# Relation scores in a four-layer graph network: one-hot rows made on ScalarE, summed by VectorE in PSUM

**Profile.** One profiled execution on the slowest core, in us unless ns is written; L12 is line 12 of the kernel. 1 busy time (PEld: TensorE's weight loads), 2 busy tenths in 40 slices (PEclk: granted clock), 3 DMA queues, 4 the chain that ended last, 5 costly groups with the idle time before them and its releaser, 6 DMA issues.

```text
span 9932.5 us, 177577 instructions
## 1 busy us (share of the span) xinstructions
PE 7686.7 (77%) x39475; PEld 6071.9 (61%) x39475; DVE 8136.9 (82%) x24716; ACT 5907.6 (59%) x18248; POOL 6764.0 (68%) x7572
## 2 busy tenths in 40 slices
PE   4444445555799998888889999888888888848998
PEld 3333444444477777766667777666666666636775
DVE  7776666666888887999978888788888888899999
ACT  6777777777977773111100006588888888846665
POOL 0377777777088887666657777666666666649994
PEclk8555565555899999999999999755555555667666
DMA  2222222222688888777766662322222222210000
GB/s 53 52 54 53 52 53 53 53 53 53 220 240 242 238 238 270 270 278 264 265 225 237 243 237 79 85 49 49 50 50 50 49 49 49 49 27 1 1 1 27
DMA packets 533201, 1157.64 MB, mean 117 GB/s; under 512 B 148671, under 2 KB 400003, under 8 KB 511823
## 3 DMA queue, kind: packets, MB, share of 16 engines
q0 software_dynamic: 244944, 483.52, 20.3%
q10 hardware_dynamic: 22752, 517.02, 13.2%
q1 hardware_dynamic: 264478, 145.75, 5.6%
HBM read 892.96 MB, written 259.26 MB: 116 GB/s over the span
## 4 chain that ended last, share of the span: by engine, by line
DVE 30%; PE 21%; POOL 17%; issue 14%; ACT 12%; DVEq 2%; DMA 2%; SPq 1%; ACTq 0%; POOLq 0%
POOL onehot L2199 9%; PE banks L1428 7%; PE banks L2056 4%; POOL step_data L1464 4%; ACT banks L1190 3%; DVE banks L1726 3%; DVE keys L1486 3%; POOL gather_ring L1464 3%; PE banks L2066 2%; PE banks L1054 2%; DVE keys L1114 2%; ACT onehot L1043 2%; DVE keys L1123 2%; ACT onehot L1041 2%; DVE keys L2036 2%
## 5 line engine op out<-in xcount | busy, mean ns | idle before, releaser
L1029 POOL DMA_INDIRECT gather_ring<-mean_rows,step_data x1660 | 1597.5, 962 | 743.9 <-issue 317.2
L1054 PE MATMUL banks<-gather_ring,onehot 128*128 128x130 f32 x3320 | 958.8, 450 | 1120.8 <-DVE arena L1087 916.3
L1428 PE MATMUL banks<-arena 128*128 128x384 bf16 x8428 | 1617.6, 332 | 29.5 <-DMA arena<-split_out 26.6
L1428 PE MATMUL banks<-arena,keys 128*128 128x384 bf16 x8330 | 1579.2, 329 | 10.2 <-DMA arena<-split_im 10.2
L1054 PEld LDWEIGHTS banks<-gather_ring,onehot 128*128 128x128 f32 x3320 | 791.1, 300 | 1283.9 <-issue 1001.7
L1428 PEld LDWEIGHTS banks<-arena 128*128 128x128 bf16 x8428 | 1167.8, 139 | 295.3 <-issue 61.4
L1428 PEld LDWEIGHTS banks<-arena,keys 128*128 128x128 bf16 x8330 | 1149.2, 138 | 258.3 <-issue 28.3
L1464 POOL DMA_INDIRECT step_data<-hidden,window_idx x888 | 1002.9, 1129 | 391.4 <-issue 252.1
L1757 POOL DMA_INDIRECT step_data<-next_rows,window_idx x992 | 942.9, 951 | 402.4 <-issue 290.6
L1980 POOL DMA_INDIRECT gather_ring<-attention_rows,step_data x834 | 786.7, 943 | 416.3 <-PE banks L2056 271.2
L1980 POOL DMA_INDIRECT keys<-attention_rows,step_data x826 | 779.2, 943 | 387.2 <-PE banks L2056 286.9
(11 more groups left out here) (311 smaller groups left out, 19099.9 us busy)
## 6 DMA issues: line engine op xcount, KB each, us to landing
keys<-count_rows ACTq DMA_DIRECT2D x50, 3136.0 KB
arena<-count_rows ACTq DMA_DIRECT2D x50, 3136.0 KB
count_rows<-arena ACTq DMA_DIRECT2D x26, 3136.0 KB
count_rows<-keys ACTq DMA_DIRECT2D x26, 3136.0 KB
gather_ring<-mean_rows,step_data POOLq DMA_INDIRECT x1660
step_data<-next_rows,window_idx POOLq DMA_INDIRECT x992
step_data<-hidden,window_idx POOLq DMA_INDIRECT x888
gather_ring<-attention_rows,step_data POOLq DMA_INDIRECT x834
```

Of the source, the lines that this page charges most:

```text
L1029: e.indirect_dma_start(ring_at(rings.slot(name, i), SUM_COLS, SUMS - 1), None, rows, bass.IndirectOffsetOnAxis(src_idx[:, i:i + 1], 0), bo ...
L1054: e.matmul(pass_bank[i % N_SUM_BANKS][:, 0:SUMS], onehot[:, i % STEP_SLOTS, :], ring_at(rings.slot(name, i), SUM_COLS, SUMS), start=True, ...
L1428: m = e.matmul(pass_bank[n % 2][:, 0:SPLIT_COLS], counts[t % 2][:, :, h], split[:, h, :], start=(h == 0), stop=(h == NODE_TILES - 1))
```

**Starting point.**

- median of 3 runs: 9930.99 us (9929.73 to 9936.26)
- profiled execution: 9934.95 us, span 9932.5 us
- TensorE busy: 7686.7 us (77%)
- VectorE busy: 8136.9 us (82%)
- ScalarE busy: 5907.6 us (59%)
- GpSimd busy: 6764.0 us (68%)
- relations on VectorE: 3894 to 5948 us of the span, 200 x 2 operations

**Reference program.**

```python
x = _layernorm(x + L0(x, src, dst)); x = _layernorm(x + L1(x, edge_index))   # mean; two complex layers
# L2: attention over the edges
Ws, Wd, Wr = jnp.split(attn_fc_w, 3, axis=1)
a = hs @ Ws.T + h[dst] @ Wd.T + emb_rel[etype] @ Wr.T       # 200 relations
e = jax.nn.leaky_relu((a @ attn_fc2_w.T)[:, 0], 0.01)       # then softmax by dst, weighted sum
x = _layernorm(x + L2(...)); x = _layernorm(x + L3(...))
```

**Modification.** ScalarE now makes the one-hot row of a relation (1660 columns, bf16) in two passes: |number - type|, then relu(1 - that). It is woven into ScalarE's two loops, eight steps ahead of VectorE's use. Two buffers are taken in turn, so ScalarE may be up to two relations ahead. VectorE does one operation for a relation, sum = one-hot * score + sum, with the sum in PSUM, and copies the sum to SBUF at the end. The numbers of relations from 128 on come from a new small table.

```diff
-EARLY_RELATIONS = 70
+EARLY_RELATIONS, REL_LAG = 70, 8
...
+    iota_rest = sb("iota_rest", [P, RELATIONS - P])
...
-    picked = banks[:, 2 * BANK_WORDS:2 * BANK_WORDS + STEPS]
+    score_sum = banks[:, 2 * BANK_WORDS:2 * BANK_WORDS + STEPS]
+    type_hot = [keys_all[:, i * (STEPS // 2):(i + 1) * (STEPS // 2)].bitcast(BF16) for i in range(2)]
...
+        own().tensor_scalar(iota_rest[:, :], row_int[:, 0:RELATIONS - P], float(P), None, ALU.add).then_inc(n.sem, n.up())
...
         e.wait_ge(counted, ROUND)
-        own().memset(edge_score, 0.0).then_inc(n.sem, n.up())
         for r in range(RELATIONS):
-            own().tensor_scalar(picked, edge_type[:, 0:STEPS], float(r), rel_score[:, r:r + 1], ALU.is_equal,
-                                ALU.mult).then_inc(n.sem, n.up())
-            own().tensor_tensor(edge_score, edge_score, picked, ALU.add).then_inc(n.sem, n.up())
-            yield
+            hot, score = type_hot[r % 2], rel_score[:, r:r + 1]
+            e.wait_ge(rel_near, r + 1)
+            if r == 0:
+                e.tensor_scalar(score_sum, hot, score, None, ALU.mult).then_inc(n.sem, n.up())
+            else:
+                own().scalar_tensor_tensor(score_sum, hot, score, score_sum, ALU.mult, ALU.add).then_inc(n.sem, n.up())
+            yield
+        own().tensor_copy(edge_score, score_sum).then_inc(n.sem, n.up())
         mark["rel_end"] = n.n
+
+    def rel_scalar(e):
+
+        e.wait_ge(built, ROUND)
+        for r in range(RELATIONS):
+            hot, number = type_hot[r % 2], iota_row[:, r:r + 1] if r < P else iota_rest[:, r - P:r - P + 1]
+            if r >= 2:
+                e.wait_ge(rel_steps.sem, r - 1)
+            e.activation(hot, edge_type[:, 0:STEPS], ACT.Abs, bias=number, scale=-1.0).then_inc(rel_far)
+            e.wait_ge(rel_far, r + 1)
+            e.activation(hot, hot, ACT.Relu, bias=ones[:, 0:1], scale=-1.0).then_inc(rel_near)
+            yield
...
-        weave(window2_vector(e), relations, ROUND - 2 * HOT_AHEAD, RELATIONS - EARLY_RELATIONS)
+        weave(window2_vector(e), relations, ROUND - 2 * HOT_AHEAD, RELATIONS - EARLY_RELATIONS, REL_LAG)
...
-        for _ in first_scalar(e):
-            pass
-        window2_scalar(e)
+        types = rel_scalar(e)
+        weave(first_scalar(e), itertools.islice(types, EARLY_RELATIONS), 2 * ROUND + DENSE_LEAD - REL_LAG, EARLY_RELATIONS,
+              ROUND + DENSE_LEAD + GROUPS - REL_LAG)
+        weave(window2_scalar(e), types, ROUND - 2 * HOT_AHEAD - REL_LAG, RELATIONS - EARLY_RELATIONS)
```

More of the change, by code:

```diff
@@ L490, in program @@
     rel_steps = Tally(sem("relation_score_steps"))
+    rel_far = sem("relation_distances_made")
+    rel_near = sem("relation_onehots_made")
     hist_high = sem("source_high_onehots")
```

**Outcome.** The edit saved 1.7% of the run time.

The changed kernel takes 9762.74 us (median of 4 runs, 9758.88 to 9767.37); the kernel before takes 9933.62 us beside it (4 runs). The ratio is 0.9828, 95% interval 0.9811 to 0.9845: 171 us or 1.7% faster.

A forecast was written before the change was run, and what follows sets the result against it. VectorE was taken to bound the first part; in the second TensorE was busy 272.04 of 300 us, waiting for VectorE's norm. Gains of 100 and 5 us sum to 105 us, so 9826 us, range 9770 to 9900.

The forecast's parts named there:

- The costs: Per relation: VectorE's 1.94 + 1.88 us become one operation of 1.95 us; ScalarE gains two passes of some 1.55 us.
- The second dense pass (70 relations): Until about 5010 us: 130 us leave VectorE's path, some is lost to ScalarE's blocks and gathers; 100 us gained.
- The third step: In the second dense pass: TensorE can give back no more than its idle 155 us.
- The third pass (130 relations): After about 5010 us: at most 75.8 us of norm wait, most given back behind ScalarE's blocks; 5 us gained.
- The way to the other side: ScalarE's in-order blocks cost about 2 us at each of 145 tile ends beyond savings, ending near 9960 us; slower 0.06.

**Why the prediction named the right way and too small a gain.**

**What the change did.** The kernel became 171 us faster (ratio 0.9828, 0.9811 to 0.9845) because VectorE got rid of one of two 1.9 us operations for each of 200 relations, in a stretch where TensorE waited for VectorE. The second dense pass, with 70 of the relations, became 124.5 us shorter and the third, with 130, 50.2 us. In the second pass it is mostly the load that counts: with the two old operations merely woven as two steps it became 25 us shorter. In the third it is the length of VectorE's undivided block: the same weaving gave 51 us there. With the one-hot passes of ScalarE left out of the changed kernel, it took 9753.88 us against 9762.74 us, so VectorE's relief is the whole of the gain, and ScalarE's new work takes some 10 us off it. Put the other way round, with ScalarE's passes there and VectorE's load kept as it was by an extra pass, it took 9980.59 us, 46 us more than before.

**The costs were right on VectorE and slightly low on ScalarE.** I estimated 1.95 us for the multiply-and-add and 1.55 us for a ScalarE pass; they took 1.943 us and 1.67 to 1.68 us. I had scaled from a 2048-column pass of 1.889 us. That pass is a plain copy without a bias operand, and a copy of 128 columns took 0.281 us in the same trace; a line through the two gives an estimate of 1.56 us for 1660 columns. So the scaling was not the fault: the new passes read a bias for each partition, and the copy did not, which leaves some 0.1 us for that operand. The Trainium skill, page "ScalarE: Activation LUTs", section "What ACT_TABLE_LOAD costs", gives about 280 ns + 0.833 ns for each column with a pointer bias, an estimate of 1663 ns for 1660 columns; the trace has 1668 ns for the first pass and 1681 ns for the second.

**The second dense pass (70 relations): the reasoning held, the size was 100 us against 124.5 us.** The prediction said that VectorE binds this stretch, that 130 us leave its path, and that TensorE can give back no more than its idle time. The first two stand: with VectorE's load kept, this stretch took 1120.5 us against 1118.9 us before and 994.4 us after. The third step was incomplete: it left out the clock. TensorE's waits for VectorE and ScalarE fell by 89.4 us, close to what I counted, but its busy time fell by another 35.1 us. Some 3 of these are 16 matmuls that had been done before the stretch began; the other 32 us are the same matmuls at a better clock. This is the kernel before, around a wait of 3.53 us that ended at 3928.5 us (TensorE busy, granted clock, DMA share, GB/s):

```profile
core 0: us, PE busy (x), PEclk, DMA share, GB/s
3920.00:3925.00 5.00, 4.98 (x31) 1.00 0.37 76
3925.00:3930.00 5.00, 1.49 (x6) 0.71 0.98 416
3930.00:3935.00 5.00, 5.00 (x20) 0.61 0.97 384
3935.00:3940.00 5.00, 5.00 (x32) 1.00 0.89 277
```

After the wait the engine is busy all of the next 5 us and yet does 20 matmuls instead of 32: most of that slice ran at 1.2 GHz instead of 2.4 GHz. Over the whole stretch the granted clock was 0.95 before and 0.98 after. Taken in slices of 5 us, the busy time times what the clock lacked of full speed adds up to 40 us before and 11 us after. The difference is an estimate of 29 us for the clock, beside the 32 us found. Not every wait costs clock: one of 2.00 us that ended at 3958.4 us left it at 1.00. Nor does the clock follow the sum of the waits: with the two old operations woven as two steps, the waits fell by 33.6 us and the clock was 0.94. The Trainium skill has this rule on the page "TensorE: Matmul & The Clock Gate", section "HAM oscillation — how this bites in real kernels": a wait between bursts of matmuls, if it is long enough, sends the array back to the half clock, and the next burst starts there. By that rule such a wait costs more than its own length, and the trace agrees for the wait of 3.53 us.

**The third pass (130 relations): this step failed, 5 us against 50 us.** The prediction said that 75.8 us at most could be had and that ScalarE's 3.1 us blocks, ahead of the norm's square root and the eviction, would give nearly all of it back. With the passes taken out of the changed kernel the stretch stayed at 1281.8 us against 1282.7 us, so they gave back nothing that shows. Beside the old VectorE load the same passes did cost: there they lengthened the stretch from 1332.9 to 1370.6 us. So the loss shows only beside the long VectorE block, and I had charged it to a kernel in which that block is halved.

TensorE waited 85.2 us for the norm before and waits 37.3 us now. For ScalarE's eviction it waits 8.9 us instead of 0.4, and its busy time fell by 15.8 us, which the prediction had left out here too. Why the passes cost nothing now isn't settled. The hand-overs may have room for them once VectorE's block is short, or the gathers, which hold this stretch at 1282 us, may hide what they cost. No run took the passes out together with some of the gathers.

**What I hadn't seen: in the third pass it is the block, not the load, and there is a floor.** Weaving VectorE's two old operations as two separate steps, with no change of work, took this stretch to 1281.7 us, the whole gain. Without any relations it stayed at 1282.8 us. In four kernels (as changed, without ScalarE's passes, without any relations, and with the old operations woven apart) this stretch is the same within 1.1 us, and in all four GpSimd's 992 gathers, issued back to back at 1.26 us, take 1252 us of it. An eighth of the gathers left out shortened it to 1247.6 us in the changed kernel. In the kernel before the same edit bought 12.5 us of 1332.9 us, hardly more than the scatter of 10 us. So in the third pass this change turned a wait for VectorE into a stretch bound by gathers.

**The way to the other side** that I named was blocks that cost 2 us at each of 145 tile ends beyond what is saved. Its sum doesn't come out: 145 x 2 is 290 us, and that much beyond what is saved would end near 10,220 us, not near 9960 us. A cost of ScalarE's blocks showed itself as 46 us in the kernel that kept VectorE's load, and not in the kernel as changed. In the second dense pass the changed kernel's TensorE waits 71.7 us for VectorE and ScalarE, and 60.1 us without ScalarE's passes. So they cost some 10 us there, as the length of the stretch also says (994.4 against 984.9 us), though two kernels with the same program there differed by as much.

**What to carry to other kernels.**

Move work from the engine that others wait for to one that is busy a tenth of the time, even when it costs the idle one nearly twice as much: 3.35 us on ScalarE bought 1.88 us on VectorE here, and that paid. The Trainium skill, page "ScalarE: Activation LUTs", section "Rules for kernel authors", sends relu and simple arithmetic to VectorE by speed; this case went against it and gained 171 us, so who waits for whom decides before speed does. When engines hand tiles to each other at fixed steps, read the longest undivided block as well as the load: weaving two operations as two steps instead of one gave 74 us without removing any work. Look at the granted clock after the longer TensorE waits, for what it costs comes on top of their length, and ask which engine binds next: a gain stops at the next floor, here the gathers.

**What the runs showed of the hardware.**

- The granted clock of TensorE fell to 0.61 in the 5 us after a wait of 3.53 us and was back at 1.00 in the next; after a wait of 2.00 us it stayed at 1.00. Over the second dense pass waits shrank by 89.4 us and the same matmuls took some 32 us less (clock 0.98 instead of 0.95); with the same operations woven in shorter blocks the waits shrank by 33.6 us and the clock did not rise (0.94).
- GpSimd's indirect gathers of 128 rows have a pace of their own when VectorE frees their buffers in time: 0.944 us and 0.3 us of issue each, and 1252.3, 1251.8, 1251.6 and 1252.6 us for 992 of them in four kernels with very different loads on VectorE and ScalarE.
- A VectorE multiply-and-add over 1660 columns of bf16 with the sum in PSUM took 1.943 us, as long as the compare-and-multiply that it replaced (1.942 us): the fused operation cost nothing beyond one of the two.
- A ScalarE pass over 1660 columns of bf16 with a bias read for each partition took 1.668 us; a line through the copies without one (0.281 us for 128 columns, 1.889 us for 2048) gives an estimate of 1.56 us.
